# Routed experts fed by transposing DMAs: PE's program written out, other engines in longer loops, shared weights in pieces

### What does this kernel compute?

```python
def reference(x, w_dkv, w_q, w_uk, w_uv, w_o, gate_w, expert_gate_up, expert_down,
              shared_gate_up, shared_down, shared_gate_vec):   # x: (16, 256, 256) float32
    xn = layernorm(x)
    # attention: B=16, S=256, 16 heads of 16, ALiBi slope 0.0625, causal
    c_kv = xn @ w_dkv.T                                        # KV_DIM = 128
    q, k, v = heads(xn @ w_q.T), heads(c_kv @ w_uk.T), heads(c_kv @ w_uv.T)
    scores = einsum('bqhd,bkhd->bhqk', q, k) * 16 ** -0.5 + alibi_bias(S)
    attn = einsum('bhqk,bkhd->bqhd', softmax(scores), v).reshape(B, S, 256) @ w_o.T
    # experts: E=16, top K=4, inner size I=176; shared block: inner size 704
    x2 = xn.reshape(-1, 256)
    topk_w, topk_idx = top_k(softmax(x2 @ gate_w.T), 4)
    topk_w = topk_w / topk_w.sum(-1, keepdims=True)
    combine = (one_hot(topk_idx, 16) * topk_w[..., None]).sum(1)
    shared = silu_mul(x2 @ shared_gate_up.T, 704) @ shared_down.T * sigmoid(x2 @ shared_gate_vec.T)
    sparse = sum(silu_mul(x2 @ expert_gate_up[e].T, 176) @ expert_down[e].T * combine[:, e:e+1]
                 for e in range(16))
    return x + attn + (shared + sparse).reshape(x.shape)
```

### Which lines change?

The normalised rows are split into fp16 high and low parts before they are turned and scattered (`rows_split_hi` on ACT, `rows_split_lo` on GpSimd), and `xs_d` holds both parts, 512 fp16 numbers in a row. In the expert stage a transposing DMA brings each tile in turned, straight into the operands of `gate_up`; PE's `rows`, ACT's `rows_hi` and DVE's `rows_lo` are gone. PE's rounds are written out for all 144 tiles. ACT and DVE loop over three rounds at a time, behind twelve peeled rounds, in each of which one of twelve pieces (384 columns) of the shared weights is split. The stores to `y_d` move from SP's queue to GpSimd's, which runs its renumbering of slots (`MOVES` steps) ahead of them. For the shared block, PE turns the two fp16 parts of each group of rows, and ACT and DVE copy them out.

```diff
 SMALL = [(W_ALL - CH, CH), (W_Q, W_ALL - CH - W_Q)]
-SHARED = [(c, CH) for c in range(W_F, W_Q, CH)]
+PIECE = CH // 4
+SHARED = [(c, PIECE) for c in range(W_F, W_Q, PIECE)]
...
+MOVES = 2 * (E - 1) + 4
 assert NF % 2 == 0 and TT == TOPK == 4 and EW <= CH and len(SMALL) == 2 and E == 2 * NG
...
+    xs_d = nc.dram_tensor("xs_d", (DRAM_TILES * P, 2 * H), F16, kind="Internal").ap()
     base_d = nc.dram_tensor("base_d", (B, P, QT * H), F32, kind="Internal").ap()
...
 
         hx, a = view(a, [2, 2 * P])
 
-        xn1, a = view(a, [TT, H])
+        xg, _ = view(a, [U, 2 * KC, P], F16)
+        xn1, a = view(a, [TT, 2, H], F16)
         xn = [xn0, xn1, xn2]
-        xg = xn1
...
-        slotf, b = view(8704, [TILES * TOPK])
-        over, b = view(b, [TILES * TOPK])
-        gap, b = view(b, [TILES * TOPK])
-        held = [view(at, [CH])[0] for at in (1024, 1024 + CH, 7168)]
+        held = [view(at + i * PIECE, [PIECE])[0] for at in (1024, 1024 + CH, 7168) for i in range(CH // PIECE)]
         a = 11280
...
@@ -368,39 +369,39 @@
             for g in range(-STEPS - 3, STEPS * (B + 2) + 1):
                 yield g, g // STEPS, g % STEPS
 
-        def expert_rounds(eng, steps, between=None):
+        def expert_rounds(eng, steps, between):
 
 
             last = SLOT_TILES // U
-            peeled = len(SHARED) if between else 1
+            peeled = len(SHARED)
+            assert peeled % BODY == last % BODY == 0
 
             def take(i, u, k):
                 n = i * U + u - k
                 r = i if u >= k else i - 1
                 if steps[k] is None or (isinstance(i, int) and not 0 <= n < SLOT_TILES):
                     return
-                steps[k](*((n, (u - k) % U, r) if k == 3 else (n, (u - k) % U)))
+                steps[k](*((n, (u - k) % U, r) if k == 2 else (n, (u - k) % U)))
 
             for i in range(peeled):
                 for u in range(U):
-                    for k in range(4):
+                    for k in range(3):
                         take(i, u, k)
-                if between:
-                    between(i)
-            with eng.Fori(peeled, last) as i:
-                for u in range(U):
-                    for k in range(4):
-                        take(i, u, k)
-            for u in range(3):
-                for k in range(4):
+                between(i)
+            with eng.Fori(peeled // BODY, last // BODY) as i:
+                for j in range(BODY):
+                    for u in range(U):
+                        for k in range(3):
+                            take(i * BODY + j, u, k)
+            for u in range(2):
+                for k in range(3):
                     take(last, u, k)
 
         @block.sync
         def _(sp):
 
             for s, n in ((wlo_done, 2),
-                         (tx_ps, U), (xgl_done, 2), (h_done, 2), (htl_done, 2), (y_done[0], 1), (y_done[1], 1),
...
             sp.dma_start(xres, xb_v[0]).then_inc(xres_in, 16)
-            sp.wait_ge(xn_done, TT)
+            sp.wait_ge(split_lo, 1)
             rows_in(2)
             sp.wait_ge(small_done, 2)
...
 
             tile_row = sp.alloc_register("tile_row")
-            xs_v, y_v = (d.rearrange("(j p) h -> j p h", p=P) for d in (xs_d, y_d))
+            xs_v = xs_d.rearrange("(j p) h -> j p h", p=P)
 
             def tile_in(i, u):
                 sp.reg_load(tile_row, trow[0:1, bass.ds(i * U + u, 1)])
-                sp.wait_ge(tx_ps, i * U + u + 1)
-                sp.dma_start(xg[:, u], xs_v[sp.snap(tile_row, min_val=0, max_val=DRAM_TILES - 1)]).then_inc(xg_in[u], 16)
+                if not isinstance(i, int) or i:
+                    sp.wait_ge(gu_ps, (i - 1) * U + u + 1)
+                sp.dma_start_transpose(out=xg[:, u], in_=xs_v[sp.snap(tile_row, min_val=0, max_val=DRAM_TILES - 1)])\
+                  .then_inc(xg_in[u], 16)
 
             for n in range(-1, B + 3):
...
                         tile_in(0, u)
-                    for i, (c, w) in enumerate(SHARED):
-                        sp.dma_start(held[i], wall[:, c:c + w]).then_inc(held_in[i], 16)
-
-            sp.wait_ge(bs_done, 16 * B)
+
+            def shared_piece(i):
+                c, w = SHARED[i]
+                sp.dma_start(held[i], wall[:, c:c + w]).then_inc(held_in[i], 16)
+
             base_v = base_d.rearrange("(g b) p h -> g p b h", b=BG)
 
             def base_load(g):
                 sp.dma_start(yout[:, g % 3].rearrange("p (b t) h -> p b (t h)", b=BG), base_v[g]).then_inc(base_in[g % 3], 16)
 
-            for g in range(3):
-                base_load(g)
-
-            def tile_out(i, u):
-                sp.wait_ge(y_done[u % 2], i * (U // 2) + u // 2 + 2)
-                sp.dma_start(y_v[i * U + u], yb[:, u]).then_inc(ys_done[u], 16)
-
-            for u in range(U):
-                tile_in(1, u)
-            with sp.Fori(2, SLOT_TILES // U) as i:
+            def expert_round(i):
                 for u in range(U):
                     tile_in(i, u)
-                    tile_out(i - 2, u)
-            for i in range(SLOT_TILES // U - 2, SLOT_TILES // U):
-                for u in range(U):
-                    tile_out(i, u)
+
+            shared_piece(0)
+            for i in range(1, len(SHARED)):
+                expert_round(i)
+                shared_piece(i)
+            sp.wait_ge(bs_done, 16 * B)
+            bounds = [len(SHARED) + i * (SLOT_TILES // U - len(SHARED)) // 4 for i in range(5)]
+            for g in range(4):
+                with sp.Fori(bounds[g], bounds[g + 1]) as i:
+                    expert_round(i)
+                if g < 3:
+                    base_load(g)
 
 
...
@@ -542,17 +545,21 @@
                     steps += 1
                     link(pool, nw_step, 0, ins, steps)
 
-                for _ in range(NEWTON):
+                for i in range(NEWTON):
+                    scale = XS if i == NEWTON - 1 else 1.0
                     step(nc.gpsimd.tensor_tensor(nwt, rstd, rstd, ALU.mult))
                     step(nc.gpsimd.tensor_tensor(nwt, nwt, var, ALU.mult))
-                    step(nc.gpsimd.tensor_scalar(nwt, nwt, -0.5, 1.5, ALU.mult, ALU.add))
+                    step(nc.gpsimd.tensor_scalar(nwt, nwt, -0.5 * scale, 1.5 * scale, ALU.mult, ALU.add))
                     step(nc.gpsimd.tensor_tensor(rstd, rstd, nwt, ALU.mult))
-                if gp >= 3:
-                    pool.wait_ge(xt_ps, 2 * (gp - 3) + 2)
-                    pool.wait_ge(scat[(gp - 3) % 2], 256 * ((gp - 3) // 2 + 1))
                 for t in range(TT):
-                    nc.gpsimd.tensor_scalar(xn[gp % 3][:, t], xin[gp % 2][:, t], mv[:, t, 0:1], rstd[:, t:t + 1],
+                    nc.gpsimd.tensor_scalar(xin[gp % 2][:, t], xin[gp % 2][:, t], mv[:, t, 0:1], rstd[:, t:t + 1],
                                             ALU.subtract, ALU.mult).then_inc(xn_done, 1)
+
+            def rows_split_lo(gp):
+                pool.wait_ge(split_hi, gp + 1)
+                nc.gpsimd.tensor_tensor(xn[gp % 3][:, :, 1], xin[gp % 2], xn[gp % 3][:, :, 0], ALU.subtract)\
+                  .then_inc(split_lo, 1)
+                pool.wait_ge(split_lo, gp + 1)
 
             def weights_lo(e):
                 pool.wait_ge(whi_done, e + 3)
...
+            assert moved == 1
             for e in range(1, E):
                 step(nc.gpsimd.tensor_scalar(over, slotf, float(e * REGION * P), coef[:, e - 1:e], ALU.is_ge, ALU.mult))
                 if e > 1:
@@ -604,8 +613,15 @@
             for i in range(2):
                 pool.wait_ge(scat[i], 16 * TILES * TOPK // 2)
             step(nc.gpsimd.tensor_copy(slot[:, :], slotf))
+            assert moved == MOVES
+
+            y_v = y_d.rearrange("(j p) h -> j p h", p=P)
+            with pool.Fori(0, SLOT_TILES // U) as i:
+                for u in range(U):
+                    pool.wait_ge(y_done[u % 2], i * (U // 2) + u // 2 + 2)
+                    nc.gpsimd.dma_start(y_v[i * U + u], yb[:, u]).then_inc(ys_done[u], 16)
             for u in range(U):
-                pool.wait_ge(ys_done[u], 16 * SLOT_TILES // U + 16)
+                pool.wait_ge(ys_done[u], 16 * SLOT_TILES // U)
 
             for g in range(NG):
...
             def rows_turned_hi(gp, c, src):
                 act.wait_ge(xt_ps, gp * KC + c + 1)
-                nc.scalar.activation(xhi[:, c, gp * GT:(gp + 1) * GT], src[:, :], ACT.Copy, scale=XS).then_inc(xhi_done, 1)
+                nc.scalar.copy(xhi[:, c, gp * GT:(gp + 1) * GT], src[:, 0:GT]).then_inc(xhi_done, 1)
+
+            def rows_split_hi(gp):
+                act.wait_ge(xn_done, gp * TT + TT)
+                if gp >= 3:
+                    act.wait_ge(xt_ps, 2 * (gp - 3) + 2)
+                    act.wait_ge(scat[(gp - 3) % 2], 256 * ((gp - 3) // 2 + 1))
+                nc.scalar.copy(xn[gp % 3][:, :, 0], xin[gp % 2]).then_inc(split_hi, 1)
 
             def weights_hi(e):
                 act.wait_ge(w_in[e % 2], 16 * (e // 2) + 32)
...
                 act.wait_ge(y_ps, n + 1)
```

(164 more changed lines are left out.)

30 lines of the change are left out of this document (10 added, 20 removed).

### What does the profiler show before the change?

One profiled execution on the slowest core, in us unless ns is written; L12 is line 12 of the kernel. 1 busy time (PEld: TensorE's weight loads), 2 busy tenths in 40 slices (PEclk: granted clock), 3 DMA queues, 4 the chain that ended last, 5 costly groups with the idle time before them and its releaser, 6 DMA issues.

```text
span 887.1 us, 23414 instructions
## 1 busy us (share of the span) xinstructions
PE 771.3 (87%) x7274; PEld 494.7 (56%) x7275; DVE 619.1 (70%) x1645; ACT 454.0 (51%) x1025; POOL 385.1 (43%) x448
## 2 busy tenths in 40 slices
PE   1478888888788888768999999999999999999995
PEld 0345555555555554445666666666666555555553
DVE  5467787878788788436666666666666477777776
ACT  1246676666665556535555555555555433333331
POOL 3476758575756617453000000000000277777774
PEclk9768999999999999969999999999999999999998
DMA  9565667675756656473333343334434234444443
GB/s 259 137 199 139 215 175 227 182 224 167 212 185 187 210 139 211 144 247 103 122 121 125 124 129 119 129 122 126 127 121 130 72 97 144 146 144 143 144 121 110
DMA packets 115843, 137.05 MB, mean 154 GB/s; under 512 B 12800, under 2 KB 99712, under 8 KB 115776
## 3 DMA queue, kind: packets, MB, share of 16 engines
q1 hardware_dynamic: 100944, 97.32, 36.1%
q0 software_dynamic: 13968, 38.55, 14.1%
q10 hardware_dynamic: 864, 0.28, 0.2%
HBM read 75.15 MB, written 60.82 MB: 153 GB/s over the span
## 4 chain that ended last, share of the span: by engine, by line
PE 50%; POOL 15%; DVE 13%; issue 9%; DMA 7%; ACT 3%; SPq 2%; ACTq 0%; POOLq 0%; DVEq 0%
PE bank L1192 28%; POOL arena L616 15%; DVE arena L987 4%; PE bank L1507 4%; PE bank L1522 4%; DMA arena<-arena 3%; PE bank L1350 3%; PE bank L1278 2%; PE bank L1301 2%; PE bank L1535 2%; PE bank L1534 2%; PE bank L1292 2%; DMA arena<-in_jrow 1%; DVE arena L993 1%; SPq L427 1%
## 5 line engine op out<-in xcount | busy, mean ns | idle before, releaser
L1192 PE MATMUL bank<-whi,arena 128*128 (+1 forms) x1376 | 329.1, 296 | 9.9 <-DVE arena L1103 3.7
L616 POOL DMA_INDIRECT arena<-y_d,slot x128 | 136.7, 1068 | 334.0 <-DMA y_d<-arena 295.3
L1192 PE MATMUL bank<-wlo,arena 128*128 (+1 forms) x688 | 203.1, 295 | 0.0
L1192 PEld LDWEIGHTS bank<-whi,arena 128*128 128x128 f16 x1376 | 136.2, 99 | 73.0 <-issue 14.3
L987 DVE TENSOR_REDUCE arena<-bank 128x2 f32<-128x512 f32 (+1 forms) x192 | 123.4, 685 | 53.2 <-PE bank L1301 51.7
L670 ACT ACTIVATE arena<-bank 128x512 f32<-128x512 f32 x192 | 104.5, 593 | 76.3 <-PE bank L1301 69.5
L1192 PE MATMUL bank<-xhi,whi 128*128 128x512 f16 (+1 forms) x272 | 94.7, 348 | 3.3 <-DVE arena L980 2.7
L1192 PE MATMUL bank<-xlo,whi 128*128 128x512 f16 (+1 forms) x272 | 94.5, 348 | 0.0
L1192 PE MATMUL bank<-xhi,wlo 128*128 128x512 f16 (+1 forms) x272 | 94.5, 347 | 0.0
L1103 DVE SCALAR_TENSOR_TENSOR arena<-bank,arena 128x256 f16<-128x256 f32 x144 | 61.2, 425 | 47.2 <-ACT arena L764 43.4
L1108 DVE SCALAR_TENSOR_TENSOR arena<-bank,arena 128x176 f32<-128x176 f32 x144 | 49.2, 342 | 58.4 <-ACT arena L768 58.4
(11 more groups left out here) (181 smaller groups left out, 1410.0 us busy)
## 6 DMA issues: line engine op xcount, KB each, us to landing
arena<-xs_d SPq DMA_DIRECT2D x144, 128.0 KB, 2.0
y_d<-arena SPq DMA_DIRECT2D x144, 128.0 KB, 1.9
qk_d<-arena SPq DMA_DIRECT2D x96, 128.0 KB
arena<-qk_d SPq DMA_DIRECT2D x64, 192.0 KB
whi<-in_wall SPq DMA_DIRECT2D x8, 608.0 KB, 7.2
wlo<-in_wall SPq DMA_DIRECT2D x8, 608.0 KB
arena<-in_x SPq DMA_DIRECT2D x16, 256.0 KB
base_d<-arena SPq DMA_DIRECT2D x16, 256.0 KB, 2.9
```

The costliest lines, as they stand in the source:

```text
L616: nc.gpsimd.indirect_dma_start(yg[:, g % 2, t, k * H:(k + 1) * H], None, y_d, bass.IndirectOffsetOnAxis(slot[:, j:j + 1], 0))\
L1192: last = mm(dst, a, b, start=start and n == 0, stop=stop and n == 3 * len(pairs) - 1, **more)
```

### What were the times without the change?

| | |
|---|---|
| median of three runs | 891.9 us |
| the profiled execution: time, span | 888.99 us, 887.1 us |
| PE busy in the span | 771.3 us, 87% |
| DVE / ACT / POOL busy | 70% / 51% / 43% |
| granted TensorE clock, mean | 0.955 |
| chain that ended last: PE / POOL / DVE / DMA | 50% / 15% / 13% / 7% |

### What happened to the run time?

Run time went down by 3.5%.

The change makes the kernel faster: 860.1 us against 891.6 us (medians of ten runs each), a ratio of 0.9647 with a 95% interval of 0.9611 to 0.9683. The runs spread from 856.3 to 869.2 us, and the profiled one is among the slower, with a span of 864.5 us.

The account below looks back on a forecast made before the run. The prediction took PE to bound the expert stage before and after the change, with the DMAs keeping up. Its terms were 892 - 50 - 4 + 3 = 841 us, with a range of 826 to 866 us.

Parts of the forecast that it names:

- 144 x 0.35 = 50 us: Expert stage: 0.35 us a tile saved on PE, from the two turns plus a little register-load and loop waiting, over 144 tiles.
- PE stays the limit: Expert stage after the change: PE still sets the pace, at 1.75 us a tile, as short pieces cost the DMAs little enough.
- the DMAs will keep up: Expert stage: transposing load 1.6 us and store 0.4 us of all 16 engines, against 1.75 us a tile; called the open point.
- PE sets the pace before: Middle of the old expert stage: PE has almost no idle time between 520 and 600 us, 2.1 us a tile.
- What the two turns cost PE: Expert stage: the two float32 turns of incoming rows take 0.33 us a tile, on the path.
- What the loop cost PE: Expert stage: writing out PE's program saves a little waiting for register loads and loop; with the turns 0.35 us a tile.
- The risk that was named: Expert stage: transposing DMAs cost more than a packet of before, load and store need 2.2 us a tile, 905 us; slower 0.12.
- The 4 us from smaller weight pieces: Start of the expert stage: smaller pieces of the shared weights shorten PE's stops, an estimated 4 us saved.
- The 3 us for the longer attention stage: Attention stage: splitting first rows through one more engine and extra ACT and GpSimd passes add 3 us together.

### Why was the prediction right in direction and range, and wrong in its sum?

The prediction was 841 us with a range of 826 to 866 us; measured were 860.1 us. It said: PE paces the expert stage, the change takes 144 x 0.35 = 50 us of work from it, nearly all of it the turns of incoming rows, whose time is on the path, and PE stays the limit, as the DMAs will keep up. PE did pace the old stage. But its turns were hardly what the stage waited for, the written-out program gave far more than the "little" that was forecast, and PE did not stay the limit. That the time fell into the range is in part luck: one of these errors made the saving larger, the other took much of it back, and neither size was foreseen.

**PE sets the pace before.** Right: PE was busy for 167.36 of 170 us in the stage. This did not show that its matmuls were the limit. With its program written out, PE did the same matmuls at 1.88 us a tile in place of 2.1 us.

**What the two turns cost PE.** This step failed. The prediction put the two turns of a tile on the path, at the 0.33 us between the starts of the first turn and of the first gate matmul. With its program written out, PE needs 1.88 us a tile with the turns in it, of which they are 0.22 us, and 1.66 us without them. The tile from which the 0.33 us were read was an unusual one, in which PE had stood idle for 0.16 us with nothing to wait for that the profile shows ("issue"). The next tile of the old kernel shows 0.22 us, as most of its tiles do (median of 124 tiles between 430 and 690 us):

```profile
563.33 0.38 PE L1507 MATMUL bank<-idf,arena 128*128 128x128 f32 x2
...
563.55 0.31 PE L1192 MATMUL bank<-whi,arena 128*128 x1
```

And with PE's program in a loop the turns were hardly on the path: the changed kernel with PE's program back in its loop, so without the turns, handled 38 tiles between 520 and 600 us, as many as the old kernel did with them, and its stage took 304.5 us against 309.7 us.

**What the loop cost PE.** The prediction called it "a little". It is the larger part. The old kernel with nothing changed but PE's program written out, with one register load a round in place of one a tile, took 860.2 us, against 890.8 us for the old kernel beside it: that is as much as the whole measured gain, from the part of the change to which the prediction gave almost nothing. The other way round, the changed kernel with PE's program in a loop took 883.4 us, about 1% below the old one: the turns were gone from PE, but the engine then waited for its own stream of instructions ("issue": 51.7 us ahead of the turns of inner rows alone, against 21.6 us in the old kernel). Whether the register load of 0.3 us a tile or the branch of a round costs more was not separated.

**PE stays the limit.** This is the other step that failed. PE itself went from 2.1 us to 1.66 us a tile, which for 144 tiles is 63 us, more than the 50 us of the prediction. But the expert stage fell by 27.0 us only, from 309.7 to 282.7 us, as the pace passed to SP. Its queue, alone and in order, has for each tile a register load (0.27 us), some small register instructions and the issue of the transposing DMA, which occupies it for 1.19 us where the plain one took 0.33 us. That makes 1.8 us with nothing to wait for, and 2.0 us on average with the branches, the longer ones of these issues (up to 2.4 us) and the other DMAs of that queue. With one register load for four tiles on SP, and no other edit, the changed kernel took 819.2 us, and the stage was 38.6 us shorter, at the same traffic. With plain DMAs in place of the transposing ones (rows not turned) it took 817.5 us, and PE was busy without a gap.

**The risk that was named.** The prediction looked for trouble in DMA, but in the wrong place: 16 engines at 51 ns a packet. Between 480 and 660 us SP's queue moved 49,776 packets in 34.5% of 16 engines:

```profile
q1 hardware_dynamic: 49776, 13.38, 34.5%
```

That is 0.345 x 16 x 180 / 49,776 = 20 ns each, not 51, so the 512 short packets of a tile take 0.64 us of all engines rather than 1.6 us. In the run with plain loads SP's queue had 12,912 packets in 30.9% of 16 engines in 140 us, 54 ns each, and the 128 packets of a tile took 0.43 us. The transposed tile lands 2.9 us after its issue, where the plain one takes 2.1 us, and four buffers hide that: SP waited for PE to free one for 0.7 us in all between 430 and 670 us. The Trainium skill says in "Advanced Engine Details and Errata", section X-Bar Transpose (TRN2), that transposing DMAs are as fast as regular ones. The trace does not agree: here a tile takes about 1.5 times the DMA engines' time by these averages, and its issue 3.6 times as long. "Perfetto Trace Analysis", section What "DMA-bound" means, in the Trainium skill separates kernels bound on the DMA engines from those bound on the issuing sequencer, whose track is then solid DMA slices. Here the trace is nearer to the second, with 59% of the chain of waits on the transposing DMA's line and another 16% on the register load's, while the DMA engines are busy for 0.60 of the time.

**The small terms.** The 4 us from smaller weight pieces can be found in the traces. Between 395 and 440 us, where DVE splits three large pieces at 1.76 us each, PE of the old kernel waited 3.4 us for DVE ahead of its gate matmuls:

```profile
L1192 PE MATMUL bank<-whi,arena 128*128 x111 | 29.8, 310 | 3.4 <-DVE arena L1103 3.4
```

With small pieces and plain loads PE had no idle time from 395 to 465 us. The 3 us for the longer attention stage can't be told: the stage's start lies between 380.3 and 403.2 us in kernels with the same attention stage, and moves with the granted clock there (0.95 and 0.89 between 60 and 200 us in the earliest and the latest of them).

**Main cause.** The gain of 31 us is that of PE's written-out program, shown by that part alone giving 860.2 us, and by its removal leaving 883.4 us. Beyond it the transposing DMAs give nothing in this form: what they take from PE (0.22 us a tile) is lost, as SP's queue then needs 2.0 us a tile against PE's 1.66 us. That both kernels take 860 us is chance, for their limits differ: PE at 1.88 us a tile in one, SP at 2.0 us in the other. The transposing DMAs do not bring the gain by themselves either: with them and one register load a round on SP, but PE in its loop, the kernel took 881.0 us. What the stores on GpSimd's queue and the longer loops of ACT and DVE do alone was not run.

### What carries over to other kernels?

When work moves from the busiest engine to a queue, add up that queue's own instructions for one round (register loads, address arithmetic, issue, branch) and compare the sum with the new pace of the engine, before looking at bandwidth. A busy share near 100% does not rule out that an engine's sequencer is the limit (PE was busy for 167.36 of 170 us here, and the same matmuls then went 0.22 us a tile faster); waits marked "issue" ahead of its instructions are the sign to look for. Run each part of a change alone before crediting one of them, since with several limits close together the gain of one edit depends on the others (SP's fewer register loads: 38.6 us of stage with PE written out, none with PE in its loop, 304.5 and 304.7 us). Where several values lie side by side, one register load can read them all.

### What did the runs show of the hardware?

- The issue of a transposing DMA of 128 x 512 fp16 numbers takes 1.19 us of SP's queue (1.188 us at least, 2.4 us at most), a plain one of the same bytes 0.33 us.
- A register load from SBUF takes 0.27 us on SP's queue and 0.30 to 0.31 us on PE's; one that fills four registers takes 0.30 us on SP's and 0.33 to 0.38 us on PE's.
- With transposing loads the packets of SP's queue, mostly of 256 bytes, cost 20 ns of a DMA engine on average. In the run with plain loads they cost 0.309 x 16 x 140 / 12,912 = 54 ns at four times the size.
- Two float32 turns of 128 x 128 cost PE 0.22 us from start to start when its sequencer is ahead, and 0.33 us in a tile in which it was not.
